# Two 3x3 convolution layers on 8x1024x1024 images: image blocks split by column parity, 16 wide and 32 narrow matmuls in a step in place of 64 narrow ones

**Profiler page.** How to read it: one execution, slowest core, us unless ns; L and a number is a source line. 1 busy time by engine, 2 the same in 40 slices (tenths; PEclk the granted TensorE clock), 3 DMA queues, 4 the chain that set the end, 5 groups by cost and what they waited for, 6 DMA issues and landing times.

```text
span 3136.3 us, 140869 instructions
## 1 busy us (share of the span) xinstructions
PE 2486.8 (79%) x67696; PEld 1480.7 (47%) x67696; DVE 1389.5 (44%) x2477; ACT 1041.9 (33%) x561; POOL 60.5 (2%) x310
## 2 busy tenths in 40 slices
PE   0688878878788787887788878797887878889787
PEld 0454435544355443554445544454543545446455
DVE  7774225733257332673237632385124752235400
ACT  0233333333234233333333333343332333334333
POOL 0000000000000000000000000000000000000000
PEclk9998999988899899998999989998998988899899
DMA  9557996589966799667996779958797577983766
GB/s 401 228 226 265 350 393 267 232 265 346 386 265 253 293 355 404 241 237 298 370 398 232 271 286 373 379 232 278 282 398 310 219 261 275 371 338 131 276 266 261
DMA packets 129161, 934.15 MB, mean 298 GB/s; under 512 B 14544, under 2 KB 15824, under 8 KB 15952
## 3 DMA queue, kind: packets, MB, share of 16 engines
q1 hardware_dynamic: 73728, 529.87, 45.2%
q10 hardware_dynamic: 54864, 395.27, 31.6%
HBM read 530.58 MB, written 394.51 MB: 295 GB/s over the span
## 4 chain that ended last, share of the span: by engine, by line
PE 76%; issue 14%; DMA 5%; DVE 4%; ACT 0%; ACTq 0%; SPq 0%
PE acc L705 75%; DVE x_stats L478 2%; DMA ring<-x 2%; DMA layer_out<-ring 1%; DVE y_stats L495 1%; DMA cache<-x 1%; DMA bias_in<-b 0%; ACT ring L418 0%; PE acc L717 0%; PE acc L660 0%; DMA out<-ring 0%; PE acc L680 0%; DVE x_agg L521 0%; DVE minus_var L534 0%; DVE off L532 0%
## 5 line engine op out<-in xcount | busy, mean ns | idle before, releaser
L705 PE MATMUL acc<-cache,w_conv 32*32 32x511 f32 (+1 forms) x36864 | 1420.6, 632 | 205.3 <-issue 205.0
L705 PE MATMUL acc<-ring,w_conv 32*32 32x511 f32 (+1 forms) x29696 | 1227.9, 649 | 259.6 <-issue 214.3
L705 PEld LDWEIGHTS acc<-cache,w_conv 32*32 32x32 f32 x36864 | 835.8, 106 | 713.2 <-issue 496.5
L705 PEld LDWEIGHTS acc<-ring,w_conv 32*32 32x32 f32 x29696 | 632.9, 107 | 733.5 <-issue 571.3
L418 ACT ACTIVATE cache<-acc,out_bias 128x2048 f32<-128x2048 f32 (+1 forms) x288 | 566.2, 1966 | 908.3 <-PE acc L705 908.3
L418 ACT ACTIVATE ring<-acc,out_bias 128x2044 f32<-128x2044 f32 (+1 forms) x232 | 456.0, 1966 | 1006.3 <-PE acc L705 1006.2
L478 DVE BATCH_NORM_STATS2 x_stats<-cache 128x6 f32<-128x512 f32 x576 | 354.8, 682 | 936.3 <-DMA cache<-x 936.3
L495 DVE BATCH_NORM_STATS2 y_stats<-ring 128x6 f32<-128x511 f32 x480 | 295.6, 678 | 356.2 <-ACT ring L418 356.1
L495 DVE BATCH_NORM_STATS2 y_stats<-cache 128x6 f32<-128x511 f32 x576 | 354.6, 678 | 157.7 <-ACT cache L418 157.7
L478 DVE BATCH_NORM_STATS2 x_stats<-ring 128x6 f32<-128x512 f32 x448 | 274.3, 678 | 0.3 <-DMA ring<-x 0.3
L660 PE MATMUL acc<-x_agg,const_t 128*128 128x1 f32 x16 | 3.3, 275 | 98.0 <-DVE x_agg L500 98.0
(11 more groups left out here) (58 smaller groups left out, 159.9 us busy)
## 6 DMA issues: line engine op xcount, KB each, us to landing
ring<-x SPq DMA_DIRECT2D x240, 1024.0 KB, 8.3
cache<-x SPq DMA_DIRECT2D x144, 1024.0 KB, 9.4
out<-cache ACTq DMA_DIRECT2D x144, 1024.0 KB, 9.3
layer_out<-ring ACTq DMA_DIRECT2D x120, 1026.0 KB, 7.0
ring<-layer_out SPq DMA_DIRECT2D x120, 1026.0 KB, 12.4
out<-ring ACTq DMA_DIRECT2D x112, 1024.0 KB, 9.0
x_strip<-strips SPq DMA_DIRECT2D x8, 136.0 KB, 4.8
const_t<-consts ACTq DMA_DIRECT2D x1, 461.5 KB, 3.5
```

The source lines that it names most:

```text
L705: last = nc.tensor.matmul(to[32 * e:32 * e + 32, a, 0:n], w_conv[q, layer, z:z + 32], moving, start=(dt == 0 and du == 0), stop=(dt == 1 a ...
```

**Starting point.**

- time before, median of 3 runs: 3140.92 us (3132.31 to 3142.43)
- time of the profiled execution: 3138.18 us
- its span: 3136.3 us
- mean granted PE clock: 0.925
- PE busy: 2486.8 us, 79%, 67696 instructions
- PEld busy: 1480.7 us, 47%, 67696 instructions
- DVE busy: 1389.5 us, 44%
- ACT busy: 1041.9 us, 33%
- POOL busy: 60.5 us, 2%
- DMA: 934.15 MB, mean 298 GB/s
- chain of waits: PE 76%, issue 14%, DMA 5%, DVE 4%
- PE idle before convolution matmuls, "issue": 419.3 us in 268 waits
- eviction of a step (ACT, mean): 1966 ns

**Task.**

```python
def _gn(v, G=4, eps=1e-5):
    B_, C_, H_, W_ = v.shape
    g = v.reshape(B_, G, C_ // G, H_, W_)
    m = jnp.mean(g, axis=(2, 3, 4), keepdims=True)
    s = jnp.var(g, axis=(2, 3, 4), keepdims=True)
    return ((g - m) / jnp.sqrt(s + eps)).reshape(v.shape)

# x: (8, 8, 1024, 1024); both weights (8, 8, 3, 3); padding 1 on every side
x = x + _L0_conv_ref(_gn(x), L0_conv_weight, L0_conv_bias)
x = x + _L1_conv_ref(_gn(x), L1_conv_weight, L1_conv_bias)
return x
```

**Modification.** The two columns of a block pair no longer sit side by side: even and odd columns of blocks lie on different sets of 32 partitions ("sides") of one half of 64, and each half holds 4 units of 2 bands with 256 columns each. A product whose even and odd targets are both in the same half is now one matmul with 32 rows and 64 columns of weights (`to_both`); the rest stays 32x32 (`to_one`). A step has 16 of the first and 32 of the second, each over 512 columns (510 in one kind of layer 0), from two pieces of 256 columns. The strip step changes alike. Layer 0's output rows have 8 pieces of 257 (before: 4 of 513). Statistics are still four calls a row; the eviction of the strip is in two parts, and there is one more bias product and one more small DVE operation for each image.

```diff
-COLS = W // 2
-BANDS = 4
-PITCH = COLS + 1
-SLOT = BANDS * PITCH
+HALVES, UNITS, PAIR, DUOS = 2, 4, 2, 256
+BANK = PAIR * DUOS
+ROW = UNITS * BANK
+PITCH = DUOS + 1
+SLOT = UNITS * PAIR * PITCH
...
-                    evict(t, y_view(place("x", b, l))[:, :, 1:COLS], acc[t % 2][:, :, 0:COLS - 1], 0, 2 * b + 1)
+                    to = y_view(place("x", b, l)).rearrange("p a f i -> p (a f) i")[:, :, 0:DUOS]
+                    evict(t, to, acc[t % 2][:, :, :].rearrange("p a (f i) -> p (a f) i", f=PAIR), 0,
+                          2 * b + 1).then_inc(evicted, 1)
...
-                for i in range(BANDS):
-                    last = nc.vector.bn_stats(y_stats[:, (at + i) * 6:(at + i + 1) * 6], slot[:, i, 1:COLS])
+                for a in range(UNITS):
+                    last = nc.vector.bn_stats(y_stats[:, (at + a) * 6:(at + a + 1) * 6], slot[:, a, :, 1:DUOS])
...
+            def quadrant(half, side):
+                return slice(64 * half + 32 * side, 64 * half + 32 * side + 32)
+
+            def to_both(t, layer, rows, start):
+                w = W0 * layer
+                for dt in range(2):
+                    for a in range(UNITS):
+                        side = (a + layer) % 2
+                        q = quadrant(a // 2, side)
+                        for half in range(HALVES):
+                            moving = rows[dt][q, a % 2 + 2 * half, :, 0:DUOS]
+                            last = nc.tensor.matmul(acc[t % 2][64 * half:64 * half + 64, a, :],
+                                                    w_conv[q, w + 64 * dt:w + 64 * dt + 64], moving,
+                                                    start=start and dt == 0, stop=not start and dt == 1,
+                                                    skip_group_check=True)
+                return last
+
+            def to_one(t, layer, rows, start):
+                w = W0 * layer + 128
+                for dt in range(2):
+                    for du in range(2):
+                        z = w + 32 * (2 * dt + du)
+                        for a in range(UNITS):
+                            side = (a + 1 - layer) % 2
+                            q = quadrant(a // 2, side)
+                            for half in range(HALVES):
+                                e = quadrant(half, (a + du) % 2)
+                                row = rows[dt][q, a % 2 + 2 * half]
+                                to = acc[t % 2][e, a, :]
+                                if layer == 0 and du == 0:
+                                    to = to.rearrange("p (f u) -> p f u", f=PAIR)[:, :, 1:DUOS]
+                                    moving = row[:, :, 0:DUOS - 1]
+                                elif layer == 0:
+                                    moving = row[:, :, 0:DUOS]
+                                else:
+                                    moving = row[:, :, du:du + DUOS]
+                                last = nc.tensor.matmul(to, w_conv[q, z:z + 32], moving, start=start and dt == 0,
+                                                        stop=not start and dt == 1, skip_group_check=True)
+                return last
+
             def convolve(t, layer, rows):
-                to = acc[t % 2]
-                for dt, du in ((0, 0), (0, 1), (1, 1), (1, 0)):
-                    z = 32 * (2 * dt + du)
-                    for a in range(BANDS):
-                        q = slice(32 * a, 32 * a + 32)
-                        for e in range(BANDS):
-                            if layer == 0:
-                                n = COLS - 1
-                                moving = rows[dt][q, e * COLS + du:e * COLS + du + n]
-                            else:
-                                n = COLS
-                                moving = rows[dt][q, e * PITCH + du:e * PITCH + du + COLS]
-                            last = nc.tensor.matmul(to[32 * e:32 * e + 32, a, 0:n], w_conv[q, layer, z:z + 32], moving,
-                                                    start=(dt == 0 and du == 0), stop=(dt == 1 and du == 0))
-                last.then_inc(conv_done, 1)
+                to_both(t, layer, rows, True)
+                to_one(t, layer, rows, False).then_inc(conv_done, 1)
```

More of the change, by code:

```diff
@@ L22 @@
 RING = 7
+W0, W1 = 448, 256
 STEPS = 1 + YROWS + ROWS
@@ L36, in step_1, with first_row @@
     return b * STEPS + 1 + YROWS + k
+def first_row(h, fp, f):
+    return ROWS * (2 * UNITS * h + PAIR * fp + f)
 def layout_x(x):
-    v = x.reshape(B, C, H // 2, 2, COLS, 2).transpose(0, 2, 3, 5, 1, 4)
-    v = v.reshape(B, H // 2, 32, COLS)
-    pad = np.zeros((B, H // 2 + 2, 32, COLS), np.float32)
+    v = x.reshape(B, C, H // 2, 2, W // 2, 2).transpose(0, 2, 3, 5, 1, 4)
+    v = v.reshape(B, H // 2, 32, W // 2)
+    pad = np.zeros((B, H // 2 + 2, 32, W // 2), np.float32)
     pad[:, 1:-1] = v
-    rows = np.empty((B, XROWS, BANDS, 32, BANDS, COLS), np.float32)
@@ L45, in layout_x @@
-    strips = np.empty((B, BANDS, 32, 2, BANDS, XROWS), np.float32)
-    for i in range(BANDS):
[L47 to L53, removed]
@@ L56, in layout_out @@
-def layout_out(o):
-    v = o.reshape(B, ROWS, BANDS, 2, 2, C, BANDS, COLS)
-    v = v.transpose(0, 5, 2, 6, 1, 3, 7, 4)
+    rows = np.empty((B, XROWS, HALVES, 2, 32, UNITS, PAIR, DUOS), np.float32)
+    strips = np.zeros((B, HALVES, 2, 32, 2, UNITS, PAIR, XROWS), np.float32)
+    for h in range(HALVES):
+        for fp in range(UNITS):
+            for f in range(PAIR):
+                at = first_row(h, fp, f)
+                band = pad[:, at:at + XROWS]
+                for side in range(2):
+                    odd = int(side != fp % 2)
+                    rows[:, :, h, side, :, fp, f] = band[:, :, :, odd::2]
+                    strips[:, h, side, :, 0, fp, f] = band[:, :, :, odd].transpose(0, 2, 1)
+                    if odd:
+                        strips[:, h, side, :, 1, fp, f] = band[:, :, :, W // 2 - 1].transpose(0, 2, 1)
@@ new lines, in layout_x @@
+    return rows.reshape(B, XROWS, P, ROW), strips.reshape(B, P, 2 * UNITS * PAIR * XROWS)
+def layout_out(o):
+    v = o.reshape(B, ROWS, HALVES, 2, 32, UNITS, PAIR, DUOS)
+    image = np.empty((B, H // 2, 32, W // 2), np.float32)
+    for h in range(HALVES):
+        for fp in range(UNITS):
+            for f in range(PAIR):
+                at = first_row(h, fp, f)
+                for side in range(2):
+                    image[:, at:at + ROWS, :, int(side != fp % 2)::2] = v[:, :, h, side, :, fp, f]
+    v = image.reshape(B, H // 2, 2, 2, C, W // 2).transpose(0, 4, 1, 2, 5, 3)
@@ L63, in block_index, with layout_blocks, in_order, layout_weights @@
     return p // 16 % 2, p // 8 % 2, p % 8
-BLOCKS = [(0, 0), (0, 1), (1, 0), (1, 1)]
-def layout_weights(w):
-    out = np.zeros((P, 2, 4, 32), np.float32)
+def layout_blocks(w, dt, du, only=None):
+    out = np.zeros((P, 32), np.float32)
     for p in range(P):
         r, c, ch = block_index(p)
[L73 to L81, removed]
+        for q in range(32):
+            r1, c1, co = block_index(q)
+            kh, kw = 2 * dt + r - r1, 2 * du + c - c1
+            if 0 <= kh < 3 and 0 <= kw < 3 and only in (None, c1):
+                out[p, q] = w[co, ch, kh, kw]
+    return out
+def in_order(layer, a_block, b_block):
+    side = np.arange(P)[:, None] // 32 % 2
+    a_first = side == layer
+    return np.where(a_first, np.concatenate([a_block, b_block], 1), np.concatenate([b_block, a_block], 1))
+def layout_weights(w, layer):
+    parts = [in_order(layer, layout_blocks(w, dt, 1), layout_blocks(w, dt, 0)) for dt in range(2)]
+    parts += [layout_blocks(w, dt, du) for dt in range(2) for du in range(2)]
+    if layer == 0:
+        parts += [in_order(0, layout_blocks(w, dt, 1, 1), layout_blocks(w, dt, 0)) for dt in range(2)]
+        parts += [layout_blocks(w, dt, 0, 0) for dt in range(2)]
+    return np.concatenate(parts, 1)
 def layout_bias(b):
@@ L96, in layout_constants @@
                        (r == 0) / ROWS], 1)
[L97 to L103, removed]
+    half, side = p // 64, p // 32 % 2
+    pads = np.stack([(half == 0) & (r == 0), (half == 1) & (r == 1)], 1)
+    edge = np.ones((P, 2, UNITS))
+    for a in range(UNITS):
+        edge[(side == a % 2) & (c == 0), 0, a] = 0
+        edge[(side == a % 2) & (c == 1), 1, a] = 0
     edge = edge.reshape(P, -1)
@@ L157, in build @@
         const_t = sb("const_t", [P, consts.shape[1]])
-        w_base = sb("w_base", [P, 2, 256])
+        w_base = sb("w_base", [P, W0 + W1])
         bias_in = sb("bias_in", [P, 2])
[L160 to L166, removed]
+        w_conv = sb("w_conv", [P, W0 + W1])
+        x_strip = sb("x_strip", [P, 2, UNITS, PAIR, XROWS])
+        y_strip = sb("y_strip", [P, UNITS, PAIR * YROWS])
+        edge_t = sb("edge_t", [P, 2, UNITS, PAIR * YROWS])
+        s_stats = sb("s_stats", [P, NS * UNITS * 6])
+        y_stats = sb("y_stats", [P, (YROWS * UNITS + 4) * 6])
+        w_sum = sb("w_sum", [P, 4, 4, 32])
         w_part = sb("w_part", [P, 3, 32])
@@ L186, in build @@
```

(91 more changed lines are left out.)

126 lines of the change are left out of this document (66 added, 60 removed).

**Estimate beforehand.** The prediction took PE to bound layer 0 and DMA to bound late layer 1. From 3141 us it took 119 us (layer 0) and 28 us (layer 1), added 27 us for collisions and waits: about 3020 us, between 2890 and 3170.

**Effect.** The kernel now needs 10.7% less time.

The changed kernel takes 2801.15 us (median of 4 runs, 2799.58 to 2820.24), the kernel before 3141.68 us on the same chip (median of 4, 3132.31 to 3153.74). The ratio is 0.893, with a 95% interval of 0.888 to 0.898. It is faster by 340 us, outside the range that was predicted, on its fast side.

The account below looks back on a forecast made before the run.

Parts of the forecast that it names:

- the saving in the array: Layer 0 steps: about half of the 0.90 us above a 3.44 us floor comes back, 119 us in all.
- Layer 1 as bound by DMA: Late layer 1: DMA holds PE, so 0.33 us is saved only in a third of 256 steps, 28 us.
- The limit by DVE: Layer 0: DVE, busy 17.86 of 20 us, wouldn't let much more than the 119 us through.
- The strongest rival: Layer 0: two tile widths run badly side by side, 1 us more on 264 steps, about 3350 us; slower 0.22.

**Why the prediction was wrong.**

The direction was right, the reason was not, and the time, forecast at 3020 us within 2890 to 3170 us, came out at 2801 us.

**The main cause.** Before the change PE stood still for its own code. It ran 256 records (128 passes and 128 weight loads) in each step of about 4.1 us, which is one block of 16384 B of code. In bursts of data the block came too late: 262 pauses, 565 us in all, ended 1.1 to 1.6 us after a block had landed, every one of them after the same record in a count by 256. The transfer of a block took 1.0 us as ever; its start came 4.0 us after PE had entered the block ahead, where it was 1.0 us beside under 50 GB/s. 86% of the blocks fetched beside over 380 GB/s of data were followed by one, and 1% of those beside under 50 GB/s. With the change a block lasts 5.6 us (a step of 4.18 us has 192 records, a block 256), and 45 pauses of 71 us in all are left. With the transfers of rows cut to 3% and every instruction kept, the kernel before took 2385 us and had 5 pauses, the changed kernel took 2437 us. So the data cost the one 756 us and the other 365 us, and the difference is more than the whole gain of 340 us.

The Trainium skill, in "Runtime: NRT & Kernel Launch" under "Instruction fetch mechanics", says that code comes in blocks of 16 KiB, 256 instructions, over a DMA queue, and that this is mostly hidden. The size agrees with the trace (530 packets of 16384 B). That it is hidden holds here only where little data moves (5 pauses in 530 blocks); beside full transfers the measurement says otherwise (262).

**The step that failed: the saving in the array.** I took 0.43 us as the length of a pass, so 3.44 us as the floor of a step, and called the 0.90 us above it a cost of issuing and loading, half of which would come back. That made 119 us of layer 0. None of it came: the undisturbed step was 3.8 to 4.2 us before, 4.06 us on average, and is 4.18 us now. With little data layer 0 went from 1040 to 1070 us, and the whole changed kernel is 2% slower. The spacing of a few weight loads isn't the pace of a step. The wide matmuls do run quicker, 1.91 us for their half of the work against 2.27 us for the narrow half, but a step now changes its width twice. Before each change the weight loads stop for 0.81 to 0.84 us. Within one width the gap is 0.17 to 0.32 us, and the kernel before, with one width, showed no such stops with little data. The Trainium skill, "TensorEngine Tiling (Array Packing)", section "Tiling Modes", says that a change of the mode drains the array. This trace agrees: the first load of the new width starts at 482.26 us, when the last matmul of the old one ends (482.33 us). With the wide matmuls cut in two the stop before the narrow ones was 0.38 us. How much of the step the changes of width cost wasn't measured by itself.

**What was left out of the sum.** The profile had the answer in view: 419 us of PE's idle time before convolution matmuls stood under "issue", 14% of the chain of waits, in 268 pauses, and "issue" means that no semaphore or engine was waited for. The prediction has no term for it. I read 4.34 us a step in a quiet stretch of layer 0 and took it for all steps, while the median step of that layer was 4.49 us, the mean 5.29 us, and a tenth were over 7.7 us. I named 119 us for layer 0; its steps gave 203 us. As nothing was saved in the array, the right direction was luck: it came from pauses that the sum didn't hold.

**Layer 1 as bound by DMA.** I read 423 GB/s and 382 passes in 20 us as DMA holding PE, and gave the layer 28 us. Its steps saved 103 us, and the mean data rate of the kernel rose from 298 to 333 GB/s with the same bytes. The pauses for code sat in just these stretches (86% of the blocks beside over 380 GB/s), so the busy DMA engines were in part the limit and in part what made PE's code late. What remains is the limit: DMA has 25% of the chain now, and PE's longest wait in total, 124.5 us, is for rows that come back from DRAM.

**The limit by DVE.** I held that DVE, busy 17.86 of 20 us in a stretch of layer 0, would let little more through. It didn't bind: the layer got 15% shorter, with DVE busy 16.87 of 20 us in a stretch where PE had no idle time at all.

**The strongest rival** was that tiles of two widths lose more than they save, with 1 us more a step. It was right in its sign and wrong by a factor of ten: with the transfers of rows cut to 3% the change cost 51 us over 520 steps, 0.1 us each.

Not separated: how much of the 340 us is the pauses themselves and how much the slower clock. The mean granted clock rose from 0.925 to 0.949 (2.4 GHz is 1), and was 0.98 in both kernels with little data. The kernel before was at the lower level, 1.2 GHz, for 473 us in 100 stretches, the changed one for 287 us in 49. Outside of its pauses the kernel before ran 37.5 records a us at the lower level and 62.9 at the upper, so I estimate that the lower clock cost it about 140 us; for the changed kernel the records give no such estimate. Nor was code alone added without any cost of its own: 64 fulfilled waits a step for PE doubled the step whatever the data. Cutting the wide matmuls in two brought the time back to 3148 us, of which the price in the array, 205 us, shows with little data (2642 against 2437 us). 141 us more came only with all of it, a number that the differences between chips make uncertain by some 20 us.

**What to carry to other kernels.**

Count the instructions of an engine against its time: a kernel whose PE runs a block of 256 records in about 4 us waits for its code once its data moves at 300 to 400 GB/s, and fewer, larger instructions pay there even if the array isn't a bit faster. The mark in a profile is idle time under "issue" that comes back at a distance of 256 instructions or a multiple of it, whatever the instruction, and is rare where DMA is quiet. To tell this from the cost of the work, cut the transfers and keep every instruction; cutting them by half isn't enough, since bursts keep their rate.

**What the runs showed of the hardware that was not expected.**

- PE's code competes with data. In the kernel before (a block in 4.1 us) the share of blocks followed by a pause rose from 1% at under 50 GB/s to 86% at over 380 GB/s. At over 380 GB/s it was 73% at a block in 4.6 us, 17% at one in 5.6 us and 1% at one in 8.3 us. The pauses ended 1.1 to 1.6 us after the block had landed; what happens in that time no record shows.
- Beside data a block's transfer isn't longer, it starts later: 4.0 us after PE's entry into the block ahead at over 380 GB/s, 1.0 us at under 50 GB/s (kernel before, medians). It took 0.99 us where a pause followed and 1.12 us elsewhere. PE's code was fetched no further ahead than that: in seven of the traces no fetch started more than 1.0 us before PE's entry into the block ahead.
- A semaphore wait that is long fulfilled isn't free for PE between matmuls: 64 more instructions of this kind a step, and one wait that rode on each matmul, took 4.14 us. That is 65 ns for each of the 64 if those that ride cost nothing, which wasn't measured.
- Cutting 16 wide matmuls of 512 columns into 32 of 256 lengthened a step by 0.40 us, 25 ns for each matmul more.
